# A new order around the first attention, with small products of the ones tile where TensorE may wait

### Which function is being tuned?

```python
def fake_quant(v, s, z):
    return (clip(round(v / s + z), 0, 255) - z) * s

x = x + fake_quant(ln(x)) @ fake_quant(ctx)          # first "attention"
xf = ln(x)                                           # mixture of low-rank experts
h = relu(layernorm(xf @ gw1.T + gb1) * gamma + beta)
gates = h @ gw2.T + gb2                              # 8 experts, top 2, softmax over the two
w = onehot * top_gate * (counts <= capacity)
x = x + xf @ weight.T + lora(xf, w)
t = ln(x)                                            # second attention
x = x + softmax((t @ Wq.T + bq) @ (ctx @ Wk.T + bk).T / sqrt(512)) @ ctx
t = ln(x)                                            # last linear layer, 16 low-rank updates
x = x + t @ W.T + bias + sum_e w_e * (t @ A_e.T) @ B_e.T
```

### Which lines change?

- Quantised values: ScalarE or VectorE writes the scaled values straight into unsigned bytes, and one further pass subtracts 128. The clip and the rounding by a large constant are gone. The row sums come from an accumulating output of VectorE instead of one-column products of TensorE, and the quantised rows are turned in bfloat16.
- Second normalisation: ScalarE writes rows that are only centred (`xsum - 512 x`, `xsum` being accumulated where the residual is written), and the inverse root is applied behind the products, as the factor `nrs = -rstd/512`. The row sums `sa` are then added by four extra passes of ScalarE over the residual.
- TensorE's list is reordered: the first quantised tile is turned before the last passes of the weight product, the key bias is split, the second batch's quantised products stand between steps of the main product, and the query bias moves behind the gate product.
- At four places eight 128-column products of the ones tile are put in, into banks that are written again afterwards.
- The other lists follow: on GpSimd the second half of the context comes ahead of wT's low parts, and the fourth row of the query bias comes later. `la` is loaded ahead of the second batch's context, and the two halves of the context's transpose are loaded on separate conditions.

```diff
@@ ScalarE, VectorE @@
-                nc.scalar.activation(qt[t][:], x[:, t, :], ACT.Relu, bias=aff[:, t:t + 1], scale=rstd[:, t:t + 1])\
+                nc.scalar.activation(xu[t][:], x[:, t, :], ACT.Identity, bias=aff[:, t:t + 1], scale=rstd[:, t:t + 1])\
...
+            def centred(t):
+
+                act.wait_ge(S["x1_ready"], t + 1)
+                nc.scalar.activation(y[t][:], res[:, t, :], ACT.Identity, bias=xsum[:, t:t + 1], scale=-float(D))\
+                    .then_inc(S["y_ready"], 1)
+
+            def add_row_sum(t):
+
+                act.wait_ge(S["sa_ready"], 1)
+                act.wait_ge(S["y_ready"], t + 1)
+                act.wait_ge(S["nrs_ready"], t + 1)
+                nc.scalar.activation(res[:, t, :], res[:, t, :], ACT.Identity, bias=sa[:, t:t + 1]).then_inc(S["sa_added"], 1)
...
+            def l0_integers(t):
+
                 dve.wait_ge(S["x_u"], t + 1)
-                ts(qt[t][:], qt[t][:], QMAX, MAGIC, ALU.min, ALU.add).then_inc(S["aq_ready"], 1)
-
-            def ctx_round(i):
+                ts(aq[t][:], xu[t][:], MID, None, ALU.subtract, ALU.add, accum_out=aqsum[:, t:t + 1])\
+                    .then_inc(S["aq_ready"], 1)
+
+            def ctx_levels(i):
+
                 b, rows = half[i]
-                dve.wait_ge(S["ctx_u"], i + 1)
-                ts(cu[b][:, rows], cu[b][:, rows], QMAX, MAGIC, ALU.min, ALU.add).then_inc(S["cr_ready"], 1)
+                dve.wait_ge(d_ctx[i], 16)
+                ts(cu[b][:, rows], ctx[:, b, rows], con[:, 1:2], V("zero")[:, 1:2], ALU.mult, ALU.add)\
+                    .then_inc(S["ctx_v"], 1)
...
@@ GpSimd @@
             inverse_root(LN1, TPB)
             ctx_integers(0)
             ctx_integers(1)
+            inverse_root(LN1 + TPB, TPB)
+            ctx_integers(2)
+            low("la_hi", 1, "la_lo", la_l[:], la[:], la_h[:])
+            ctx_integers(3)
             bias_rows(2)
             add_bias_rows(2)
-            inverse_root(LN1 + TPB, TPB)
-            bias_rows(3)
-            add_bias_rows(3)
+            wT_low(0)
+            wT_low(1)
+            wT_low(2)
             inverse_root(LN2, TPB)
-            low("la_hi", 1, "la_lo", la_l[:], la[:], la_h[:])
-            wT_low(0)
-            ctx_integers(2)
-            ctx_integers(3)
-            for k in range(1, KT):
-                wT_low(k)
+            wT_low(3)
             inverse_root(LN2 + TPB, TPB)
@@ TensorE @@
+            def keep_warm(to, n):
+
+                for _ in range(n):
+                    mm(to[:, 0:P], ones_b[:], ones_b[:], start=True, stop=True)
...
-            pe.wait_ge(S["id_ready"], 4)
+            for k in range(KT - 1):
+                weights(k, ((wq_h, wk_h), (wq_l, wk_h), (wq_h, wk_l)))
+            weights(KT - 1, ((wq_h, wk_h),))
             turn_quantised(0)
+            weights(KT - 1, ((wq_l, wk_h), (wq_h, wk_l)))
             turn_quantised(1)
             column_sums(0)
             quantised(0)
             quantised(1)
-            key_bias()
-            query_bias()
+            key_bias(range(2))
+            turn(LN2, 0)
+            key_bias(range(2, KT))
+            turn(LN2, 1)
+            pe.wait_ge(S["base_ready"], TPB)
+            keep_warm(bank[LA_BANK[0]], 8)
+            first_layer(0)
+            first_layer(1)
+            pe.wait_ge(S["m_lo"], 1)
+            keep_warm(bank[0], 8)
+            main(0, range(1))
+            main(1, range(1))
             turn_quantised(2)
-            turn(LN2, 0)
-            turn(LN2, 1)
             turn_quantised(3)
-            first_layer(0)
+            main(0, range(1, 2))
+            main(1, range(1, 2))
             column_sums(1)
             quantised(2)
             quantised(3)
-            first_layer(1)
-            main(0, range(KT))
-            main(1, range(2))
+            main(0, range(2, 3))
+            main(1, range(2, 3))
+            main(0, range(3, KT))
+            pe.wait_ge(S["m_lo"], 3)
+            keep_warm(bank[YT2_BANK[2]], 8)
             turn(LN2, 2)
+            main(1, range(3, KT))
             turn(LN2, 3)
-            main(1, range(2, 3))
+            pe.wait_ge(S["base_ready"], NT)
+            keep_warm(bank[LA_BANK[1]], 8)
             first_layer(2)
             first_layer(3)
-            main(1, range(3, KT))
             main(2, range(KT))
             pe.wait_ge(S["hn_ready"], NT)
```

More of the change, by code:

```diff
@@ L33 @@
 U32 = mybir.dt.uint32
+U8 = mybir.dt.uint8
 ACT = mybir.ActivationFunctionType
@@ L150, in two_blocks @@
         p_l = [sb(f"p_l{i}", [P, CT, P], F32R, place["cq"] + (2 + i) * CT * P * 4) for i in range(2)]
-        cu = [sb(f"cu{b}", [P, CT, D]) for b in range(BATCH)]
-        q_h = [sb(f"q_h{b}", [P, KT, SEQ], F32R, place[f"cu{b}"]) for b in range(BATCH)]
-        q_l = [sb(f"q_l{b}", [P, KT, SEQ], F32R, place[f"cu{b}"] + KT * SEQ * 4) for b in range(BATCH)]
+        q_h = [sb(f"q_h{b}", [P, KT, SEQ], F32R) for b in range(BATCH)]
+        q_l = [sb(f"q_l{b}", [P, KT, SEQ], F32R) for b in range(BATCH)]
+        cu = [sb(f"cu{b}", [P, CT, D], U8, place[f"q_h{b}"]) for b in range(BATCH)]
         y = [sb(f"y{t}", [P, D]) for t in range(NT)]
         qt = [sb(f"qt{t}", [P, D]) for t in range(NT)]
+        xu = [sb(f"xu{t}", [P, D], U8, place[f"qt{t}"]) for t in range(NT)]
+        aq = [sb(f"aq{t}", [P, D], BF16, place[f"qt{t}"] + D) for t in range(NT)]
         lb_h = sb("lb_h", [P, D], F32R, place["y3"])
@@ L164, in two_blocks @@
         tmpT_h = sb("tmpT_h", [P, NT, P], F32R)
-        aqT = [sb(f"aqT{i}", [P, KT, P], BF16, place["tmpT_h"] + i * D * 2) for i in range(2)]
+        aqT = sb("aqT", [P, 2, KT, P], BF16, place["tmpT_h"])
         vecs = sb("vecs", [P, VCOLS])
@@ L184, in two_blocks @@
         nb = sb("nb", [P, 3 * NT])
+        xsum = sb("xsum", [P, NT])
+        nrs = sb("nrs", [P, NT])
         con = sb("con", [P, 16])
         sa = sb("sa", [P, NT])
+        aqsum = sb("aqsum", [P, NT])
         hb = sb("hb", [P, NT, HID])
@@ L230, in two_blocks @@
         WARM, WARM_BANK = 40, 7
[L231 to L234, removed]
+        AQT_BANK = (4, 7, 4, 4)
+        SB_BANK = (6, 7)
+        OUT_BANK = (5, 4, 5, 4)
+        YT2_BANK = (5, 4, 2, 3)
+        C_BANK, U_BANK = 4, 7
+        LA_BANK = (6, 7)
         HN_BANK, GATE_BANK, COUNT_BANK = 4, 5, 6
@@ L251, in two_blocks, with ln_bank, la_cols @@
         FIN_BANK = (7, 5, 2, 3, 4)
+        pairs = [bank[i][:].bitcast(BF16).rearrange("p (h k t) -> p h k t", h=2, k=KT) for i in AQT_BANK]
+        turned = [pairs[t][:, t == NT - 1] for t in range(NT)]
+        def ln_bank(ln, t):
+            return bank[YT2_BANK[t] if ln == LN2 else t]
+        def la_cols(t):
+            return bank[LA_BANK[t // 2]][:, t % 2 * SEQ:t % 2 * SEQ + LA]
         @block.sync
@@ L284, in _ @@
             sp.wait_ge(S["u_done"], 1)
+            sp.dma_start(cT[0][:], ctxT_d[:, 0]).then_inc(d_cT[0], 16)
             sp.wait_ge(S["vq_ready"], 1)
-            for b in range(BATCH):
-                sp.dma_start(cT[b][:], ctxT_d[:, b]).then_inc(d_cT[b], 16)
+            sp.dma_start(cT[1][:], ctxT_d[:, 1]).then_inc(d_cT[1], 16)
             sp.wait_ge(S["la_done"], NT)
@@ L332, in ctx_integers @@
                 b, rows = half[i]
-                pool.wait_ge(S["cr_ready"], i + 1)
-                nc.gpsimd.tensor_scalar(cq[:, b, rows], cu[b][:, rows], 1.0, -(MAGIC + MID), ALU.mult, ALU.add)\
+                pool.wait_ge(S["ctx_v" if i in (1, 2) else "ctx_u"], (1, 1, 2, 2)[i])
+                nc.gpsimd.tensor_scalar(cq[:, b, rows], cu[b][:, rows], 1.0, -MID, ALU.mult, ALU.add)\
                     .then_inc(S["cq_ready"], 1)
@@ L454, in ctx_scaled @@
                 act.wait_ge(d_ctx[i], 16)
-                nc.scalar.activation(cu[b][:, rows], ctx[:, b, rows], ACT.Relu, bias=V("zero")[:, 1:2], scale=con[:, 1:2])\
+                nc.scalar.activation(cu[b][:, rows], ctx[:, b, rows], ACT.Identity, bias=V("zero")[:, 1:2], scale=con[:, 1:2])\
                     .then_inc(S["ctx_u"], 1)
@@ L464, in aqT_evac, with aqT_evac_pair @@
                 act.wait_ge(S["aqT_done"], t + 1)
[L465 to L468, removed]
+                nc.scalar.copy(aqT[:, t], turned[t]).then_inc(S["aqT_ready"], 1)
+            def aqT_evac_pair():
+                act.wait_ge(S["aqT_done"], NT)
+                act.wait_ge(S["l0_done"], TPB)
+                nc.scalar.copy(aqT[:], pairs[NT - 1]).then_inc(S["aqT_ready"], 1)
             def rows(ln, t):
-                act.wait_ge(S["nb_ready"], YT[ln] + t + 1)
+                act.wait_ge(S["nb_ready"], NB[ln] + t + 1)
                 if ln == LN4:
                     act.wait_ge(S["shift_prod"], t + 1)
-                nc.scalar.activation(y[t][:], res[:, t, :], ACT.Identity, bias=nb[:, YT[ln] + t:YT[ln] + t + 1],
+                nc.scalar.activation(y[t][:], res[:, t, :], ACT.Identity, bias=nb[:, NB[ln] + t:NB[ln] + t + 1],
                                      scale=rstd[:, ln + t:ln + t + 1]).then_inc(S["y_ready"], 1)
```

(147 more changed lines are left out.)

61 lines of the change are left out of this document (26 added, 35 removed).

### What does the profiler show before the change?

The page is one execution under the profiler, slowest core; times in us unless marked ns, Lnnn a source line. Parts: engine busy times, 40 slices in busy tenths (PEclk is TensorE's granted clock), DMA queues, the critical chain, the costliest instruction groups (busy, mean ns, idle before and its releaser), DMA issues.

```text
span 115.9 us, 1803 instructions
## 1 busy us (share of the span) xinstructions
PE 108.3 (93%) x623; PEld 89.4 (77%) x625; DVE 73.9 (64%) x213; ACT 66.1 (57%) x123; POOL 77.8 (67%) x79
## 2 busy tenths in 40 slices
PE   5999997797999999999999999999999997999990
PEld 5986864385968899867877999987788885888890
DVE  0379989999679835367899145009545917985431
ACT  4444798199983486394767564339984406344200
POOL 3099449908788784999959204999999993666000
PEclk9999999999599999999999999999999999999999
DMA  2899999997930000300000000000000000000242
GB/s 83 259 336 324 423 411 424 397 411 223 433 127 0 6 3 0 90 0 0 0 0 0 6 0 6 0 0 0 6 0 0 0 0 0 0 0 6 90 181 91
DMA packets 4185, 12.57 MB, mean 108 GB/s; under 512 B 592, under 2 KB 848, under 8 KB 3664
## 3 DMA queue, kind: packets, MB, share of 16 engines
q1 hardware_dynamic: 4176, 12.45, 28.8%
HBM read 11.40 MB, written 1.05 MB: 107 GB/s over the span
## 4 chain that ended last, share of the span: by engine, by line
PE 35%; POOL 29%; ACT 9%; DVE 9%; DMA 7%; issue 5%; SPq 4%; DVEq 0%; POOLq 0%; ACTq 0%
POOL ctx_l L339 9%; POOL cT_l L339 7%; DMA ctx<-in_ctx 7%; PE bank L965 6%; PE bank L967 5%; PE bank L966 5%; PE bank L1044 4%; ACT cu L455 4%; POOL weff_l L339 3%; POOL prod L367 3%; POOL weff L357 3%; PE bank L1060 2%; POOL rstd L315 2%; PE bank L1127 2%; PE bank L1059 2%
## 5 line engine op out<-in xcount | busy, mean ns | idle before, releaser
L315 POOL TENSOR_TENSOR rstd<-ve,mhalf 128x1 f32<-128x1 f32 (+2 forms) x12 | 8.6, 721 | 12.0 <-DVE ve L689 10.3
L475 ACT ACTIVATE y<-res,nb,rstd 128x512 f32<-128x512 f32 x12 | 9.5, 812 | 11.2 <-DVE nb L749 11.2
L754 DVE TENSOR_TENSOR yT_l<-bank,yT_h 128x512 fp32r<-128x512 f32 x12 | 8.0, 687 | 8.7 <-ACT yT_h L493 8.7
L339 POOL TENSOR_TENSOR cT_l<-cT,cT_h 128x512 fp32r<-128x512 f32 x8 | 10.2, 1298 | 0.0
L339 POOL TENSOR_TENSOR ctx_l<-ctx,ctx_h 128x512 fp32r<-128x512 f32 x8 | 10.1, 1307 | 0.0
L367 POOL TENSOR_TENSOR prod<-y,u_bc 128x512 f32<-128x512 f32 x4 | 5.2, 1292 | 6.5 <-ACT prod L518 6.5
L493 ACT CAST yT_h<-bank 128x512 fp32r<-128x512 f32 x12 | 6.7, 584 | 4.7 <-PE bank L1044 4.7
L1044 PE MATMUL bank<-ident,y 128*128 128x128 f32 x48 | 7.5, 289 | 1.1 <-ACT y L475 1.0
L1044 PEld LDWEIGHTS bank<-ident,y 128*128 128x128 f32 x48 | 5.8, 146 | 3.1 <-ACT y L475 2.4
L675 DVE BATCH_NORM_STATS2 st<-res 128x6 f32<-128x512 f32 x12 | 8.1, 686 | 0.1
L1127 PE MATMUL bank<-yT_h,m_h 128*128 128x256 f32 x32 | 8.1, 287 | 0.0
(11 more groups left out here) (180 smaller groups left out, 345.4 us busy)
## 6 DMA issues: line engine op xcount, KB each, us to landing
ctx<-in_ctx SPq DMA_DIRECT2D x4, 512.0 KB, 8.7
cT<-in_ctxT SPq DMA_DIRECT2D x2, 1024.0 KB, 6.0
wq<-in_wq SPq DMA_DIRECT2D x4, 256.0 KB, 5.0
wk<-in_wk SPq DMA_DIRECT2D x4, 256.0 KB, 5.6
x<-in_x SPq DMA_DIRECT2D x2, 512.0 KB, 7.2
wT<-in_wT SPq DMA_DIRECT2D x1, 1024.0 KB, 12.2
w1T<-in_w1T SPq DMA_DIRECT2D x1, 1024.0 KB, 16.8
out<-res SPq DMA_DIRECT2D x3, 256.0 KB, 2.0
```

What stands on the lines that cost most here:

```text
L315: nc.gpsimd.tensor_tensor(rstd[:, i:i + n], ve[:, i:i + n], mhalf[:, 0:n], ALU.pow)\
L339: nc.gpsimd.tensor_tensor(lo, raw, hi.bitcast(F32), ALU.subtract).then_inc(S[lo_sem], 1)
L475: nc.scalar.activation(y[t][:], res[:, t, :], ACT.Identity, bias=nb[:, YT[ln] + t:YT[ln] + t + 1], scale=rstd[:, ln + t:ln + t + 1]).then_ ...
L754: tt(yT_l[:, :, t, :], bank[t][:].rearrange("p (k t) -> p k t", k=KT), yT_h[:, :, t, :].bitcast(F32), ALU.subtract).then_inc(S["yT_lo"], 1)
```

### What were the times without the change?

| what | value |
|---|---|
| median of three runs | 118.55 us |
| the profiled execution's own time | 117.73 us |
| its span | 115.9 us |
| TensorE busy | 108.3 us (93%) |
| VectorE busy | 73.9 us (64%) |
| ScalarE busy | 66.1 us (57%) |
| GpSimd busy | 77.8 us (67%) |
| mean granted clock of TensorE | 0.985 |
| chain that ended last | TensorE 35%, GpSimd 29%, ScalarE 9%, VectorE 9%, DMA 7%, issue 5% |

### What happened to the run time?

Change in run time: +3.2%.

The changed kernel takes 121.7 us (median of four runs, 121.17 to 122.51) against 118.14 us for the kernel before: a ratio of 1.0316 with a 95% interval of 1.0268 to 1.0363. It is slower by 3%, where 115.3 us was forecast. The 118.14 us are the three runs known before and a fourth. Medians here take every execution, while ratios leave out those more than 1.5% above the fastest of the same kernel. The profiled execution of the changed kernel is the slowest of its four (122.51 us), with a span of 120.7 us (before: 115.9) and a mean granted clock of 0.958 (before: 0.985).

The account below looks back on a forecast made before the run. TensorE was taken to set the pace, stopped by short chains through other engines. Gains of 2.0 + 1.2 + 1.2 + 0.8 less 1.0 and 1.0 gave 3.2 us: 118.55 to 115.3 us, range 112.8 to 118.0 us (8 in 10).

Parts of the forecast that it names:

- four idle times of TensorE: TensorE's waits of 0.35, 0.47 and 0.85 us before its first quantised product and 0.81 us before second normalisation's turn: 2.0 us gained.
- a clock dip at 28 to 34 us: After the second normalisation's turn, granted clock 0.67 and 0.76 for two 3 us stretches costs 1.7 us; 1.2 us gained.
- the forecast's terms: Idle time 2.0, clock 1.2, bfloat16 turns without sixteen one-column products 1.2, staging 0.8 us gained; small products 1.0, ScalarE 1.0 lost.
- finer staging: Finer staging of the casts to eight bits, expected to add about 0.8 us of gain.
- as it is fed by the same chain: At the router, GpSimd was expected to follow TensorE's gain; only then does that gain reach the end.
- main sum: 2.0 + 1.2 + 1.2 + 0.8 - 1.0 - 1.0 = 3.2 us gained, from 118.55 to 115.3 us.
- way to a slower kernel: TensorE waits for late low parts of wT and second context half, clock falls, ScalarE's passes hold the gate: 120.5 us.
- the 32 small products: Added on TensorE at about 0.06 us each, 1.8 us in all, partly in waiting time: 1.0 us lost.
- ScalarE's four extra passes: Over the residual, 0.76 us each, 3 us, against 2.02 us idle before the router's activation: 1 us lost.
- the wait of 0.85 us: TensorE's first quantised product waits for VectorE's low half of the weight product, said to stand behind both operands' rounding.

### Why was the prediction wrong?

The main cause of the slowdown from 118.14 to 121.7 us is a gap that the new order opened on TensorE ahead of the router, and the clock that fell behind it. TensorE ended the last product ahead of the router at 44.71 us instead of 49.01 and then stood for 3.85 us, and the granted clock was 0.50 from 49 to 55 us, with 0.42 us from product to product instead of 0.23. With 64 useless products in the gap and nothing else changed the kernel took 118.45 us: 3.25 us of the loss is the clock. The gap was there because GpSimd's list held the router's inverse root until 46.48 us although its input was ready at 43.67 us. With the last rows of the query bias alone moved out of its way the kernel took 118.2 us, 3.5 us less. So the held root took away the gain that was forecast, and the clock behind the gap made the loss.

Point by point:

- The prediction gained 2.0 us from four idle times of TensorE (2.5 us in sum) and 1.2 us from a clock dip at 28 to 34 us. Locally this was right: the idle times are gone, the clock there is 1.00, and TensorE ended the main product of tile 2 at 44.71 us instead of 49.01. Of these 4.3 us, 1.05 us are the query bias, which had stood there and was moved behind the gate; the other 3.25 us are close to what the forecast's terms give up to this point without the finer staging (2.0 + 1.2 + 1.2 - 1.0 = 3.4). None of it passed the router, whose rows were turned at 48.56 us.
- The 1.2 us of clock were read from one execution of the kernel before and taken as time of the kernel. Of its 32 executions beside the experiments, 21 had a mean clock of 0.998 or more and took 117.78 us on average, and the eight at 0.985, the mean clock of the profiled one, took 118.15 us. So an execution with that much less clock was 0.4 us longer, and most executions had lost none. Where in these executions the clock fell is not on record.
- It said that GpSimd would follow, "as it is fed by the same chain". This is the step that failed. GpSimd's second root of the second normalisation was fed no earlier (38.52 us, before 38.45). TensorE started the second batch's quantised products only 1.15 us earlier than before (32.77 us against 33.92), since steps of the main product and two groups of small products now stand ahead of them. VectorE used that up: its residual passes ended 0.65 us earlier, but a low part of the weight product (0.69 us) and the factors `nrs` now stand ahead of the statistics, which started at 36.76 us, before at 36.69. The order of GpSimd's list then decided: 1.97 us of query bias rows and 1.27 us of the low part of eb stood ahead of the router's root. The move of the bias rows was plain in the change, and the kernel before had only 1.74 us of waiting at this root, less than the 1.97 us of the rows.
- It counted the clock only where the kernel before had lost it, as a gain. Its main sum never asked whether the time won would turn into a gap elsewhere and what the clock would do behind it; a falling clock stood only in its way to a slower kernel. That cost 3.25 us.
- It booked 1.0 us for the 32 small products. The size was right: without them the kernel took 120.52 us instead of 121.7, and 117.25 instead of 118.45 with the gap filled, which is 1.2 us by the medians and about 1 us by the ratios. The way was another. Two of the groups stand ahead of the second batch's quantised products, and through the statistics of those tiles they delay all that GpSimd does afterwards: without them its second root of the second normalisation followed the first quantised product 0.97 us sooner. They bought no clock that a run shows, since up to 41 us it was 1.00 without them as well. They stand where TensorE hardly waited and not where it waited 3.85 us.
- It booked 1 us for ScalarE's four extra passes, at 0.76 us each. They take 0.64 us each, and in the changed kernel they do not hold up the router's activation, which waits another 1.57 us for TensorE behind them. Only once the router is turned earlier does ScalarE show: with the router's root moved ahead of the bias rows on GpSimd it left a second gap of 1.06 us in front of the gate product, and with the bias rows early one of 0.35 us.
- It left out the query bias, which moved from a filled stretch to the place between the gate product and the expert count. There it costs about 0.9 us at full clock (2.84 us between these two instead of 1.91) and more at half clock, where its eight products take 1.84 us instead of 1.03.
- It added 0.8 us for "finer staging of the casts" with no row behind it. Nothing in the traces pays it: TensorE's lead ahead of the router is used up by the other terms.
- It read the wait of 0.85 us as standing behind the rounding of both operands. In the trace before, VectorE turned from the rounding to the statistics of tiles 2 and 3 (18.54 to 20.37 us) and wrote the low half of the weight product only then, from 20.29 us. The wait is gone in either reading.
- Its strongest way to a slower kernel, 120.5 us, had the clock right and the place wrong: it had TensorE waiting for late low parts of wT and ScalarE holding up the gate, and neither happened.

With the bias rows early and the rest of the gap filled, the same new order takes 117.04 us, 0.9879 of the kernel before by the ratio and 0.7% less by the medians. So the order is worth about 1% once its gap is closed. With the lists as they are and the small products only moved, 80 into the gap and none at the four places, it took 117.25 us (0.9944). The four groups, which the runs price at about 1 us, are still in the 117.04 us kernel, and its trace has 1.5 us more than before between the router's turn and the expert count, behind ScalarE's passes and the query bias. Neither the early bias rows without the four groups nor a query bias put back at its old place was tried.

The Trainium skill says in "TensorE: Matmul & The Clock Gate" (Part 1) that the default state is throttled and activity releases the throttle. The trace agrees: the clock fell to 0.50 behind 3.85 us of idle time, and 64 products that computed nothing kept it at 1.00.

### What carries over to other kernels?

When an order is changed so that one engine runs ahead, follow the next root, bias or flag that it will wait for back through the lists of the other engines, and see whether each of them can move too. Here one list did not, and the time won turned into a gap. Price such a gap by two things: its own length, and the work behind it at half clock. Here products that only keep TensorE busy paid directly ahead of the longest wait (3.25 us won) and not at four places where it hardly waited (about 1 us lost). And look at the clock in more than one execution before a dip in a profile is booked as time.

### What did the runs show of the hardware?

- Gaps much shorter than 3.85 us were followed by a lower clock too: with the bias rows early, behind a gap of 1.83 us, the clock was 0.50 and 0.62 in the stretches from 49 to 55 us; with the router's root first, behind two gaps of 1.13 and 1.06 us, it was 0.72 and 0.71. In the profiled execution of the kernel before it was 0.67 and 0.76 from 28 to 34 us, with an idle time of 0.81 us just before 28.39 us.
- That was not so in every execution. The kernel with the bias rows early took 117.09 us at a mean clock of 1.00, about 118 us at 0.985 and 119.6 to 120.2 us at 0.971. The kernel before varied too: 117.78 us on average at 1.00, 118.15 us at 0.985 and 120.04 us at 0.971 (three executions). What decides it in a given execution no run here shows.
- The 64 small products took 3.75 us and the 80 took 4.64 us, close to 0.058 us each.
- ScalarE adds a row value to a 128x512 tile in 0.64 us (four back to back took 2.56 us), where the scaling with two row values took 0.76 us before the change (two took 1.52 us).
